# The last two token tiles of a decoder layer, worked off as one unit of two in place of two units of one

## The diff under test

The list of units has four entries of two tiles. All calls for unit 4 go, and the calls for unit 3 handle both tiles. In TensorE's order, `normalised_transposes(3)` and `context_scores(3)` now stand on either side of the second unit's work, and `hadamard(3)` stands behind `quant_transposes(2)`, where before `hadamard(3)` stood ahead of it and `hadamard(4)` behind it.

```diff
-UNITS = ((0, 0, 2), (0, 2, 2), (1, 0, 2), (1, 2, 1), (1, 3, 1))
+UNITS = ((0, 0, 2), (0, 2, 2), (1, 0, 2), (1, 2, 2))
...
 # GpSimd
-            unit_rstd(1, 4)
...
-            unit_rstd(2, 4)
...
 # ScalarE
-            normalised_taken(4)
             rounding(0)
-            gelu(4)
             quantised_taken(0)
             sums_taken(2)
             ffn_taken(0)
             rounding(1)
+            quantised_taken(1)
             sums_taken(3)
-            quantised_taken(1)
             rounding(2)
             ffn_taken(1)
-            sums_taken(4)
             quantised_taken(2)
             rounding(3)
             quantised_taken(3)
-            rounding(4)
-            quantised_taken(4)
...
 # VectorE
-            attended_stats(3)
             crossed_stats(0)
             attended(1, (3,))
+            attended_stats(3)
             gated(1)
-            attended_stats(4)
+            cross_attended(1)
             normalise(3)
-            cross_attended(1)
-            normalise(4)
             crossed_stats(1)
             gated(2)
             quant_scale(0)
             cross_attended(2)
             gated(3)
             crossed_stats(2)
-            gated(4)
             quant_scale(1)
             cross_attended(3)
-            cross_attended(4)
             halves(3)
             quant_scale(2)
             crossed_stats(3)
-            halves(4)
-            crossed_stats(4)
             quant_scale(3)
-            quant_scale(4)
             ffn_scaled(2)
             ffn_scaled(3)
             add_residual(3)
-            ffn_scaled(4)
-            add_residual(4)
...
 # TensorE
             context_scores(2)
+            hadamard(0)
             normalised_transposes(3)
-            hadamard(0)
-            normalised_transposes(4)
-            context_scores(3)
             sums_transposes(1)
             gated_context(2)
+            context_scores(3)
             hadamard(1)
-            context_scores(4)
             quant_transposes(0)
-            gated_context(3)
             sums_transposes(2)
             ternary(0)
-            gated_context(4)
+            gated_context(3)
             hadamard(2)
             quant_transposes(1)
+            ternary(1)
             sums_transposes(3)
+            quant_transposes(2)
             hadamard(3)
-            ternary(1)
-            sums_transposes(4)
-            quant_transposes(2)
-            hadamard(4)
             ternary(2)
             quant_transposes(3)
             ternary(3)
-            quant_transposes(4)
-            ternary(4)
```

## The computation

```python
# x: (16, 512, 256) f32; ctx: (16, 64, 256) f32
x = x + attention(layernorm(x), Wq, bq, Wk, bk, Wv, bv)      # causal, one head of 256
u = layernorm(x)
h = u @ ctx.T                                                # per sequence, 64 columns
x = x + (gelu(h) * h) @ ctx
xh = layernorm(x) @ H                                        # H: 256x256 Hadamard, scaled
s = max(abs(xh), axis=-1) / 7                                # at least 1e-5 / 7
xq = clip(round(xh / s), -8, 7) * s
x = x + xq @ ternary(weight).T                               # -1, 0, 1 times a row scale
```

## The kernel as it stood

| what | value |
|---|---|
| two runs | 81.85 and 76.01 us |
| profiled execution, time | 75.69 us |
| its span, slowest core (core 1) | 73.6 us, granted TensorE clock 0.875 |
| spans of the other cores | 71.2 to 72.9 us, clock 0.911 to 0.938 |
| busy, share of the span | TensorE 84%, VectorE 78%, ScalarE 56%, GpSimd 37% |
| copy of the transposed rounded rows, one tile, two tiles (ScalarE) | 0.47 us, 0.69 us |
| largest magnitude, one tile, two tiles (VectorE) | 0.42 us, 0.69 us |
| ternary products, one tile, two tiles, at the low clock | 0.58 us, 1.06 us |
| scaling of the result, one tile (VectorE) | 0.48 us |
| residual, one tile on VectorE, undisturbed | 0.42 us |

### One profiled run, no edit

How to read it: one execution, slowest core, us unless ns; L and a number is a source line. 1 busy time by engine, 2 the same in 40 slices (tenths; PEclk the granted TensorE clock), 3 DMA queues, 4 the chain that set the end, 5 groups by cost and what they waited for, 6 DMA issues and landing times.

```text
span 73.6 us, 1199 instructions; the slowest of 8 cores (71.2 to 73.6 us)
## 1 busy us (share of the span) xinstructions
PE 61.6 (84%) x395; PEld 43.9 (60%) x395; DVE 57.1 (78%) x162; ACT 40.9 (56%) x87; POOL 27.1 (37%) x36
## 2 busy tenths in 40 slices
PE   3975977999999979999999999989999946297520
PEld 1325875335886734898589898779976724272200
DVE  4002979972767996896998999998999999999860
ACT  3300147805779298447498995762285924865500
POOL 2000600089600000019500309939719292388600
PEclk9999995556999999999999999999999998555555
DMA  0874397750000000000000000000000002100352
GB/s 1 241 209 155 30 306 199 214 177 0 0 9 0 0 0 0 0 4 4 0 9 0 0 0 0 0 0 0 0 0 0 9 0 100 42 0 0 143 186 99
DMA packets 2389, 3.93 MB, mean 53 GB/s; under 512 B 272, under 2 KB 656, under 8 KB 2384
## 3 DMA queue, kind: packets, MB, share of 16 engines
q1 hardware_dynamic: 2240, 3.80, 17.3%
q10 hardware_dynamic: 144, 0.07, 0.3%
HBM read 2.82 MB, written 1.05 MB: 53 GB/s over the span
## 4 chain that ended last, share of the span: by engine, by line
PE 44%; DVE 26%; DMA 13%; ACT 7%; issue 4%; SPq 2%
PE bank L862 38%; DMA x<-in_x 7%; DMA wvT_sb<-in_wvT 5%; DVE st L545 3%; DVE x L726 3%; DVE amax L752 3%; DVE sums L735 2%; DVE gated_h L720 2%; PE bank L986 2%; ACT L450 2%; DVE rstd_q L750 2%; DVE qs L754 1%; ACT qT L469 1%; DVE x L715 1%; PE bank L916 1%
## 5 line engine op out<-in xcount | busy, mean ns | idle before, releaser
L304 POOL TENSOR_TENSOR rstd<-var,mhalf 128x2 f32<-128x2 f32 (+1 forms) x10 | 6.6, 660 | 25.4 <-DVE var L593 21.0
L545 DVE BATCH_NORM_STATS2 st<-x 128x6 f32<-128x512 f32 x10 | 6.9, 696 | 5.1 <-DMA x<-in_x 5.1
L388 ACT ACTIVATE xn<-x,shift,rstd 128x256 f32<-128x256 f32 x6 | 3.2, 590 | 6.6 <-DVE shift L573 6.6
L425 ACT ACTIVATE prob<-bank,ebias,exp_scale 128x128 f32<-128x128 f32 (+3 forms) x8 | 4.9, 622 | 1.7 <-DVE ebias L691 1.5
L862 PE MATMUL bank<-late_sb,uT 128*128 128x128 f32 x32 | 5.2, 304 | 0.7 <-ACT uT L455 0.6
L862 PE MATMUL bank<-v_hi,pT_hi 128*128 128x256 f16 x20 | 5.5, 273 | 0.0
L862 PE MATMUL bank<-v_hi,pT_lo 128*128 128x256 f16 x20 | 5.5, 273 | 0.0
L862 PE MATMUL bank<-v_lo,pT_hi 128*128 128x256 f16 x20 | 5.4, 272 | 0.0
L862 PEld LDWEIGHTS bank<-late_sb,uT 128*128 128x128 f32 x32 | 4.4, 208 | 1.7 <-issue 1.7
L463 ACT ACTIVATE rounded<-bank,rnd,qinv 128x256 f32<-128x256 f32 x8 | 4.2, 565 | 2.1 <-DVE qinv L759 2.1
L298 POOL TENSOR_TENSOR rstd<-var,mhalf 128x2 f32<-128x2 f32 (+1 forms) x3 | 2.4, 810 | 7.1 <-DVE var L561 6.9
(11 more groups left out here) (122 smaller groups left out, 175.4 us busy)
## 6 DMA issues: line engine op xcount, KB each, us to landing
x<-in_x SPq DMA_DIRECT2D x4, 256.0 KB, 4.8
out_y<-yout SPq DMA_DIRECT2D x3, 256.0 KB, 2.1
wk_sb<-in_wk SPq DMA_DIRECT2D x1, 256.0 KB, 3.5
wq_sb<-in_wq SPq DMA_DIRECT2D x1, 256.0 KB, 5.0
wvT_sb<-in_wvT SPq DMA_DIRECT2D x1, 256.0 KB, 3.9
late_sb<-in_late SPq DMA_DIRECT2D x1, 256.0 KB, 6.1
wfT_sb<-in_wffnT SPq DMA_DIRECT2D x1, 256.0 KB, 6.6
cT_sb<-in_ctxT SPq DMA_DIRECT2D x1, 256.0 KB, 6.8
```

The lines of the kernel that those rows point to most:

```text
L304: nc.gpsimd.tensor_tensor(rstd[k][u][:], var[k][u][:], mhalf[:, 0:UNITS[u][2]], ALU.pow)\
L388: nc.scalar.activation(xn0[b][:, i, :], xb[b][:, i, :], ACT.Identity, bias=shift0[b][:, i:i + 1], scale=rstd0[b][:, i:i + 1]).then_inc(xn0 ...
L425: nc.scalar.activation(prob[b][:, i, 0:w], score_bank(b, i)[:, 0:w], ACT.Exp, bias=ebias[b][:, i:i + 1], scale=exp_scale[:, 0:1], accum_ou ...
L545: return nc.vector.bn_stats(dst.rearrange("p i s -> p (i s)"), src[:, first:first + 2, :].rearrange("p i c -> p c i"))
```

## Forecast, written ahead of the run

Bound first by VectorE, past 62 us by a dependent chain through VectorE, ScalarE and TensorE at low clock; 62.2 + 4.0 + 1.75 + 5.5 = 73.45 against 71.31, taken as 1.8 us on 76.0: 77.8 us, range 75.8 to 80.2.

## On the chip

The edit cost 6.4% of the run time.

The changed kernel is slower: median 80.48 us (79.31 to 85.35, 11 runs) against 75.61 us (74.47 to 81.85, 10 runs) for the kernel before, 4.87 us more. The ratio of the undisturbed runs is 1.064, with a 95% interval of 1.055 to 1.073.

A forecast was written before the change was run, and what follows sets the result against it.

The forecast's parts named there:

- the sum for the tail: From the third unit's scale to the end: 62.2 + 4.0 + 1.75 + 5.5 = 73.45 us against 71.31, about 2.1 us later.
- the middle: Ahead of the third unit's scale: some 0.5 us less VectorE work, its last step near 62.1 us instead of 62.55.
- The last Hadamard products behind the third unit's transposes of rounded rows: After the third unit's scale, TensorE's order delays the last unit's products: 4.0 us to their end, 3.7 us before.
- The first term: From the third unit's scale to the products' end: rounding 1.1, transposes 0.7, eight products 2.2, together 4.0 us.
- The price of eight products at the low clock: Last unit's Hadamard products on TensorE: 2.2 us for eight, as four took 1.20 us.
- The wide end: After the last scale, rounding through residual for two tiles: 5.5 us, where the last single tile took 3.5 us.
- The sum: Whole kernel: about 2.1 us later, taken as 1.8 us after a part regained, on 76.0 us undisturbed: 77.8 us.
- gains elsewhere: Units finishing earlier elsewhere regain part of the loss, so 1.8 us is taken instead of about 2.1 us.
- The strongest way to the other side: At the end: VectorE's saved 2.5 us arrives whole, products cost 1.1 instead of 2.2 us; about 75.3 us; no separate chance.

## Review

### Why the prediction was wrong

The forecast was 77.8 us, in a range of 75.8 to 80.2 us; the kernel took 80.48 us. The direction was right, and so was the sum for the tail, though two errors in it partly cancel; the middle had the wrong sign.

**The middle, forecast as a gain of 0.45 us, was a loss of 2.75 us. This is the step that failed. The main cause of the slowdown is that the merged calls, which wait for the later of two tiles, stand ahead of other units' calls in the engines' orders: in a kernel that has this order and no merged unit 2.45 of the 2.75 us were there, and 2.75 us is half of the 5.5 us that the traces show; the tail makes up the other half.** The prediction counted VectorE's instructions, saw that the merge removes some, and let the third unit's quantisation scale arrive earlier, at 62.1 us on the profiled core in place of 62.55 us. It did not follow the waits. Measured from the first unit's residual, the last step of that scale starts after 20.2 us in the changed kernel and after 17.4 us before, on all eight cores. A kernel with the five units and the tail of before, in which only the middle of the engines' orders was the new one, took 78.44 us against 76.01 us: 2.4 us, half of the loss of 4.9 us, with no unit merged (by the ratios, 1.049 against 1.064, it is three quarters), and the same distance was 19.9 us. In the merged kernel three calls were moved (the second unit's gate ahead of the last unit's statistics, the third unit's gelu ahead of the copy of the last unit's transposes, the last unit's context products ahead of the first unit's ternary products); the distance fell from 20.2 to 16.9 us, 0.55 us better than before, and the time to 78.15 us. So a gain of the size forecast was there to be had, and the order of calls spent it, and 2.75 us beyond. Whether that gain comes from the merged work or from the new places is not shown: five units were not run with these three places.

The waits can be read from two timelines. Kernel before, core 1, whose first residual starts at 45.13 us:

```profile
48.19 0.42 DVE L720 SCALAR_TENSOR_TENSOR gated_h<-bank,gel 128x256 f32<-128x256 f32 x1
...
49.89 0.69 DVE L726 TENSOR_TENSOR x<-bank,x 128x512 f32<-128x512 f32 x1 [0.23 <-PE bank L862]
50.50 0.41 DVE L586 TENSOR_SCALAR xn<-x,mv,rstd 128x256 f32<-128x256 f32 x1
50.83 0.69 DVE L545 BATCH_NORM_STATS2 st<-x 128x6 f32<-128x512 f32 x1
50.97 0.38 ACT L445 ACTIVATE uT<-bank 128x256 f32<-128x256 f32 x1 [1.74 <-PE bank L1008]
51.25 0.38 ACT L450 ACTIVATE gel<-bank 128x256 f32<-128x256 f32 x1
...
52.11 0.41 DVE L720 SCALAR_TENSOR_TENSOR gated_h<-bank,gel 128x256 f32<-128x256 f32 x1
...
58.02 0.75 DVE L726 TENSOR_TENSOR x<-bank,x 128x256 f32<-128x256 f32 x2
```

Changed kernel, core 0, whose first residual starts at 45.36 us:

```profile
49.10 0.42 DVE L713 SCALAR_TENSOR_TENSOR gated_h<-bank,gel 128x256 f32<-128x256 f32 x1
...
50.81 0.69 DVE L719 TENSOR_TENSOR x<-bank,x 128x512 f32<-128x512 f32 x1 [1.29 <-PE bank L846]
...
51.42 1.14 DVE L579 TENSOR_SCALAR xn<-x,st,rstd 128x256 f32<-128x256 f32 x2
...
52.48 0.69 DVE L538 BATCH_NORM_STATS2 st<-x 128x6 f32<-128x512 f32 x1
...
53.30 0.60 ACT L443 ACTIVATE uT<-bank 128x512 f32<-128x512 f32 x1 [3.85 <-PE bank L992]
53.80 0.38 ACT L448 ACTIVATE gel<-bank 128x256 f32<-128x256 f32 x1
...
54.21 0.42 DVE L713 SCALAR_TENSOR_TENSOR gated_h<-bank,gel 128x256 f32<-128x256 f32 x1 [0.84 <-ACT gel L448]
...
57.20 0.42 DVE L713 SCALAR_TENSOR_TENSOR gated_h<-bank,gel 128x256 f32<-128x256 f32 x1 [0.33 <-ACT gel L448]
...
59.47 0.60 PE L846 MATMUL bank<-ternT,qT 128*128 128x256 f16 x4 [0.41 <-ACT qT L467]
...
59.91 1.03 PE L846 MATMUL bank<-ctx_sb,gated_h 128*128 128x256 f32 x4
...
60.98 0.69 DVE L719 TENSOR_TENSOR x<-bank,x 128x512 f32<-128x512 f32 x1 [0.90 <-PE bank L846]
```

Each row less its core's first residual gives the delay as it builds up:

- The second unit's gate comes after 3.74 us where it was 3.06 us. The last unit's statistics can only be taken once both tiles are there, and stand ahead of the gate in VectorE's order: +0.68 us.
- Its residual comes after 5.45 us (4.76 before): +0.69. VectorE now idles 1.29 us for TensorE, where the kernel before had the statistics and the normalisation of a single tile to fill that wait, and idled 0.23 us.
- The statistics behind it come after 7.12 us (5.70): +1.42. Both tiles' normalisations stand ahead of them now, 1.14 us in place of one of 0.41 us.
- The third unit's gate comes after 8.85 us (6.98): +1.87. Its gelu stands behind the copy of the last unit's transposes in ScalarE's order. Before, a single tile's copy began at 50.97 us and the gelu at 51.25 us; now ScalarE idles 3.85 us until the copy can begin, at 53.30 us, and the gelu begins at 53.80 us.
- The last unit's residual comes after 15.62 us (12.89): +2.73. Its gate was done at 57.62 us, but its context products, all of them behind the first unit's ternary products in TensorE's order, begin at 59.91 us; before, one tile's stood ahead of those ternary products and only the other's behind.

From there to the third unit's scale both kernels take 4.53 us. How much each of the three moved calls is worth by itself was not tried.

**The last Hadamard products behind the third unit's transposes of rounded rows, and the scale behind them: right in the sum, with two terms off.** From the end of the third unit's scale the forecast had 4.0 us to the end of the products and 1.75 us for the last scale, 5.75 us together; measured were 3.6 + 2.4 = 6.05 us on six cores, against 5.1 us before. The first term was too large: the kernel before had taken 3.66 us to the same point, so eight products in place of four made that point no later. The scale was mis-sized the other way: one of its small steps took 0.85 us, in place of 0.16 us, beside a GpSimd instruction. That the errors partly cancel is luck. With only these products put first this stretch fell to 4.5 us, and the kernel took 79.47 us. The price of eight products at the low clock, forecast 2.2 us, was 2.02 us.

**The wide end, where each step behind the last scale handles two tiles: right.** Forecast were 5.5 us from the last scale to the end against 3.5 us; measured were 5.3 against 3.5 us. With the last unit handed over tile by tile it was 4.1 us (78.90 us for the kernel), so that 1.2 of the 1.8 us are overlap between two tiles that the merge gave up.

**The sum.** For the tail the forecast came to 11.25 us, and the trace has 11.35 us against 8.6 us before. The forecast then took 0.3 us off for gains elsewhere that it did not name. By the traces no such gain shows: the tail alone is 2.75 of the 5.5 us, and the middle the other 2.75 us.

**The strongest way to the other side, that VectorE's saved work arrives whole at the end and TensorE keeps its full clock, did not happen.** VectorE's saved work did not arrive at the end, because VectorE was waiting. TensorE did keep its full clock longer on two cores, where the eight products took 1.16 and 1.11 us and the stretch from the third unit's scale to the end of the last one 4.7 in place of 6.05 us: 1.35 us, too little, and not on the slowest core.

With the three calls of the middle moved and the last Hadamard products put first, the merged kernel took 77.79 us against 76.10 us, and with the tail also handed over tile by tile 76.65 us against 76.10 us, a difference within the spread of the runs. So the orders and the missing overlap make up most of the loss; whether the pairing that is left costs or gains anything was not resolved.

### What to carry to other kernels

When units are merged, look first at when the last part of the new unit becomes ready, and at what stands behind it in each engine's order: a call that waits for the later tile holds up every other unit behind it, on an engine that may look lightly loaded (ScalarE was busy 51% of the span). Small units also fill waits; instructions that vanish from the busiest engine are a gain only where that engine was not about to wait. At the end of a kernel the last unit runs with nothing beside it, so there a stage should be handed over tile by tile even where the unit is wide.

### What the runs showed of the hardware

Some small VectorE instructions end together with a GpSimd instruction that is under way, and others run beside it at their usual length. With the last Hadamard products put first, the scale's last step of 0.16 us took 1.27 us, from 67.32 to 68.59 us, beside a GpSimd addition from 67.31 to 68.57 us. In the kernel before, on core 1, the reciprocal of a scale ran freely beside a GpSimd instruction, and the step behind it was held until that ended, at 66.47 us:

```profile
65.21 1.26 POOL L339 TENSOR_TENSOR ytmp<-yrow,wsb 128x512 f32<-128x512 f32 x1
...
65.50 0.17 DVE L757 RECIPROCAL sinv<-qs 128x1 f32<-128x1 f32 x1
65.70 0.79 DVE L759 SCALAR_TENSOR_TENSOR qinv<-sinv,rstd 128x1 f32<-128x1 f32 x1
```

In the changed kernel, on core 0, the two sums and differences of halves ran through two GpSimd instructions:

```profile
61.08 1.27 POOL L339 TENSOR_TENSOR ytmp<-yrow,wsb 128x512 f32<-128x512 f32 x1 [1.85 <-issue]
61.70 2.33 DVE L728 TENSOR_TENSOR sums<-x 128x256 f32<-128x256 f32 x2
...
62.43 1.33 POOL L347 TENSOR_TENSOR yout<-ytmp,x 128x512 f32<-128x512 f32 x1
```

They took 2.33 us; with the three calls of the middle moved they fell ahead of both GpSimd instructions and took 0.76 us. By the Trainium skill, page "SBUF — State Buffer", section "Who interferes with whom", a VectorE instruction with two inputs in SBUF contends with a GpSimd instruction that reads SBUF, and one with at most one such input, outside the two-port modes, does not. By the same section VectorE in a two-port mode also contends with GpSimd, and whichever issues first keeps the shared pair of ports for its whole instruction. The rows here agree: the sums and the scale's last step read two tiles and were held, the latter until 0.02 us after the GpSimd instruction, and the reciprocal reads one and took 0.17 us. It is part of why earlier starts in this tail were worth less than their size: with the Hadamard products put first the last scale started 1.9 us earlier and ended 1.5 us earlier.

TensorE's granted clock was not the same on all cores of one execution in the tail: in the merged kernel with the three calls of the middle moved and the last Hadamard products first it was 1.00 on core 0 and 0.50 on core 1 from 63.9 to 65.5 us, in the same stretch of work, and the eight products took 1.13 and 2.05 us. What sets the one or the other was not tried. Between these two cores the stretch from the third unit's scale to the end of the last one differs by 1.5 us: 0.9 us are the products, and 0.6 us are one step of the scale that, coming later, was held by a GpSimd instruction (0.76 in place of 0.17 us).
